# A deformable-convolution block: projections a strip earlier, evictions and convolution before a distance, y positions before offsets

### Which function is being tuned?

```python
xd = relu(group_norm(conv1x1(x, w1), g1, b1))        # 128 -> 32 channels
offset1 = conv3x3(xd, w_off)                         # 18 maps: (dy, dx) of 9 taps
out1 = deform_conv(xd, offset1, w_def)               # bilinear samples at the moved taps, 32 -> 32
out = out1 + xd
out = relu(group_norm(conv1x1(out, w3), g3, b3)) + x # 32 -> 128 channels
```

### What was edited?

It changes the order in which three engines issue the work of a window, not the work. ScalarE makes both evictions of a window's fifth strip before the distance that stood between them, and keeps the projections in strips 0 and 1 in place of 1 and 2. TensorE projects in strips 0 and 1, issues the y positions before the offsets of strip 3, and convolves before the x positions of the unit three ahead. VectorE adds before the last two split steps, and sums in strips 1 and 2.

```diff
--- before.py
+++ after.py
@@ -917,15 +917,18 @@
                 for u in range(UNITS):
                     w, i = divmod(u, STRIPS)
                     evict(u, 0)
+                    if i == STRIPS - 1:
+                        evict(u, 1)
                     if u + 2 < UNITS:
                         distance(u + 2, 1)
-                    evict(u, 1)
+                    if i < STRIPS - 1:
+                        evict(u, 1)
                     if u + 2 < UNITS:
                         px_read(u + 2, 1)
                         for half in range(2):
                             hat(u + 2, half)
-                    if w and i in (1, 2):
-                        keep(w - 1, i - 1)
+                    if w and i in (0, 1):
+                        keep(w - 1, i)
                     if u + 3 < UNITS:
                         distance(u + 3, 0)
                         px_read(u + 3, 0)
@@ -1055,18 +1058,18 @@
                     fill(u)
                     if u + 2 < UNITS:
                         positions_x(u + 2, 1)
+                    if w and i in (0, 1):
+                        project(w - 1, i)
+                    if u + 2 < UNITS:
+                        positions_y(u + 2)
                     if i == 3 and w + 2 <= LAST:
                         offsets(w + 2)
-                    elif w and i in (1, 2):
-                        project(w - 1, i - 1)
-                    if u + 2 < UNITS:
-                        positions_y(u + 2)
-                    if u + 3 < UNITS:
-                        positions_x(u + 3, 0)
                     if i == STRIPS - 1 and w < LAST:
                         need(evicted, PAIRS * (u + 1))
                         need(side_drained, side_number("conv", w) - 1)
                         convolve(w, range(WROWS)).then_inc(side_filled, 1)
+                    if u + 3 < UNITS:
+                        positions_x(u + 3, 0)
 
                 for u in range(AHEAD):
                     unit(u)
@@ -1163,12 +1166,12 @@
                 for u in range(UNITS):
                     w, i = divmod(u, STRIPS)
                     if i == 0 and w:
+                        add(w - 1)
                         if w + 1 <= LAST:
                             split(w + 1, 4)
                             split(w + 1, 5)
-                        add(w - 1)
-                    elif i in (2, 3) and w:
-                        summed(w - 1, i - 2)
+                    elif i in (1, 2) and w:
+                        summed(w - 1, i - 1)
                     elif i == 4 and w + 2 <= LAST:
                         split(w + 2, 2)
                         split(w + 2, 3)
```

### Where does the old version spend its time?

The page is one execution under the profiler, slowest core; times in us unless marked ns, Lnnn a source line. Parts: engine busy times, 40 slices in busy tenths (PEclk is TensorE's granted clock), DMA queues, the critical chain, the costliest instruction groups (busy, mean ns, idle before and its releaser), DMA issues. The chain is left out here.

```text
span 453.7 us, 19446 instructions; the slowest of 8 cores (441.5 to 453.7 us)
## 1 busy us (share of the span) xinstructions
PE 331.5 (73%) x8816; PEld 186.0 (41%) x8816; DVE 242.3 (53%) x532; ACT 195.4 (43%) x335; POOL 39.1 (9%) x60
## 2 busy tenths in 40 slices
PE   0585888979887977387898878988898877775300
PEld 0132434434332435255455454554654645444000
DVE  1141756656783754427656586475955854240281
ACT  1030231413306045445666757557476574451170
POOL 4000000000001300101111111021110211000000
PEclk9896998989999887789999998899989995889655
DMA  7999999997002332213131230322310131300037
GB/s 224 322 327 324 333 320 328 331 328 246 3 10 72 83 78 68 55 24 81 23 98 48 59 86 20 87 64 54 72 32 7 32 80 24 72 5 3 5 114 256
DMA packets 29749, 54.38 MB, mean 120 GB/s; under 512 B 13360, under 2 KB 15920, under 8 KB 29568
## 3 DMA queue, kind: packets, MB, share of 16 engines
q1 hardware_dynamic: 29168, 53.07, 39.7%
q10 hardware_dynamic: 432, 0.37, 0.3%
q0 software_dynamic: 96, 0.20, 0.1%
HBM read 40.71 MB, written 5.96 MB: 103 GB/s over the span
## 5 line engine op out<-in xcount | busy, mean ns | idle before, releaser
L1141 DVE SCALAR_TENSOR_TENSOR hats<-ps_py,hats 128x504 f32<-128x504 f32 (+1 forms) x160 | 90.9, 630 | 101.3 <-ACT hats L890 66.6
L1011 PE MATMUL ps_taps<-hats,xt 32*32 32x168 f32 (+5 forms) x5760 | 114.8, 327 | 26.3 <-issue 12.1
L1011 PEld LDWEIGHTS ps_taps<-hats,xt 32*32 32x32 f32 x5760 | 89.9, 108 | 47.6 <-issue 38.3
L897 ACT ACTIVATE samples<-ps_taps 128x672 f32<-128x672 f32 (+1 forms) x80 | 54.5, 684 | 95.1 <-PE ps_taps L1011 95.1
L878 ACT ACTIVATE dist<-ps_px,neg 128x504 f32<-128x504 f32 (+1 forms) x80 | 51.5, 643 | 23.2 <-PE ps_px L979 21.0
L890 ACT ACTIVATE hats<-dist,one 128x504 f32<-128x504 f32 (+1 forms) x80 | 50.3, 686 | 0.4
L864 POOL TENSOR_TENSOR xt<-xt 128x224 f32<-128x224 f32 x40 | 31.3, 786 | 210.2 <-DVE xt L1101 199.1
L394 PE MATMUL ps_y<-xr,w_in 128*32 128x480 f32 x256 | 36.9, 663 | 14.7 <-DMA xr<-in_x 13.3
L979 PE MATMUL ps_px<-rows,selb 32*128 32x504 bf16 (+1 forms) x80 | 30.5, 382 | 17.8 <-ACTq L883 16.1
L527 DVE BATCH_NORM_STATS2 y2stat<-ps_y 128x6 f32<-128x480 f32 x32 | 20.7, 656 | 29.9 <-PE ps_y L394 29.3
L326 ACT ACTIVATE xd<-ps_y 128x256 f32<-128x256 f32 x16 | 6.2, 386 | 55.9 <-PE ps_y L403 55.8
(11 more groups left out here) (198 smaller groups left out, 347.6 us busy)
## 6 DMA issues: line engine op xcount, KB each, us to landing
xr<-in_x SPq DMA_DIRECT2D x16, 1920.0 KB, 21.8
shared<-xd SPq DMA_DIRECT2D x93, 66.0 KB, 2.0
out<-hh SPq DMA_DIRECT2D x16, 256.0 KB, 3.9
xres<-in_xown SPq DMA_DIRECT2D x10, 256.0 KB, 3.9
offset_rows<-parts SPq DMA_DIRECT2D x32, 54.0 KB
others<-in_patches SPq DMA_DIRECT2D x1, 1536.0 KB, 17.5
shared<-in_xown SPq DMA_DIRECT2D x6, 256.0 KB, 4.4
rows<-offset_rows SPq DMA_DIRECT2D x32, 35.4 KB
```

The costliest lines, as they stand in the source:

```text
L897: nc.scalar.activation(samples[:, 2 * pair:2 * pair + 2, :, first:first + p], ps_s[:, 2 * pair:2 * pair + 2, 0:WROWS * K * p].rearrange("p ...
L1011: mm = nc.tensor.matmul(ps_s[IC * j:IC * j + IC, g, lo * p:(hi + 1) * p], xt[own, row, t, part], taps[n][own, 2 * lo + r + 1:2 * hi + r + ...
L1141: nc.vector.scalar_tensor_tensor(hats_of(u)[:, m, own], ps_py[:, half, 0:n], 0.0, hats_of(u)[:, 0, own], towards, ALU.mult).then_inc(tilt_ ...
```

### How long did it take before?

| | |
|---|---|
| time, median of 3 runs | 457.93 us (457.13 to 461.72) |
| span of the profiled execution, slowest core (core 4) | 453.7 us |
| spans of the 8 cores | 441.5 to 453.7 us |
| mean granted TensorE clock, core 4 | 0.887 |
| PE busy / DVE busy / ACT busy | 331.5 (73%) / 242.3 (53%) / 195.4 us (43%) |
| PE matmul of `fill`, L1011 | 114.8 us, x5760 |
| ACT eviction L897 / distance L878 / hats L890 | 54.5 / 51.5 / 50.3 us, mean 684 / 643 / 686 ns |
| DVE tilts L1141 | 90.9 us, mean 630 ns |
| PE positions L979, x / y, mean of one | 382 / 376 ns |

### What did the forecast say?

No single engine was taken to bound phase 2's window loop: TensorE and ScalarE take turns, and the convolution's wait for the drained bank ends the fifth strip. Sum: 457.9 - 4.0 + 0.6 = 454.5 us, range 452.0 to 457.6.

### What happened to the run time?

The kernel now needs 1.0% less time.

The changed kernel took 453.18 us (median of 20 runs), the kernel before 459.00 us (median of 20, the runs taken beside it). The ratio is 0.9898, with a 95% interval of 0.9863 to 0.9932. That is 4.7 us less, between 3.1 and 6.3 us. Measured once more on another chip, the ratio was 0.9881 (0.9857 to 0.9905). The times are medians of all runs, while the ratios and their intervals compare only runs in which no die of the chip ran slower than usual, so a ratio can differ a little from that of the two times beside it.

The account below looks back on a forecast made before the run.

Parts of the forecast that it names:

- The chain: Fifth strip of each phase 2 window: reduction releases the convolution, second eviction next in line; moving both starts it 0.9 us sooner.
- the x position that now stands behind the convolution: Between the convolution and the next fill: one x position now stands there and costs 0.3 us a window.
- The step that missed: the projections: Projections moved a strip forward in phase 2 windows: they fill waits that are there; counted as nothing.
- the way to slower that the prediction feared most: First strip: projection waits for the addition, its copy delays the next distance; 1.5 us a window, about 464 us; chance 0.10.
- The term for the clock: TensorE's granted clock in the window loop: a denser TensorE may draw more spells of lower clock; 0.6 us taken off the gain.
- the prediction's terms: Phase 2 windows: about 0.6 us gained in each of six and 0.35 us in the seventh, 4.0 us in all; clock takes back 0.6.

### Why was the prediction right, and the step of it that missed?

The forecast was 454.5 us from 457.9 us, a gain of 3.4 us; measured were 453.18 us against 459.00 us, a ratio of 0.9898 (0.9863 to 0.9932), which is a gain of 4.7 us (3.1 to 6.3).

**The main cause.** In the fifth strip of each window the convolution starts 3.16 us after the fill instead of 4.03, and the next fill follows it after 3.07 us instead of 2.76: a window at TensorE's full clock is 27.55 us instead of 28.10. Three orders make this together: the y positions ahead of the offsets, both evictions ahead of the distance, and the convolution ahead of the x position. With only the y positions put back behind the offsets, the kernel took 1.0053 of the time before; with only the distance put back between the evictions 1.0087; with only the x position put back ahead of the convolution 1.0081. Their windows at the full clock were 28.4, 27.9 to 28.2 and 28.0 to 28.2 us, against 28.10 before and 27.55 with all three. (These three kept the earlier projections, and with them the loss of clock told of below: in 24, 26 and 31 of 40 windows the fill of strip 3 was slow. No run left out one of the orders with the projections in their old place.) With all three kept and the projections put back where they were, it took 0.9887 (0.9840 to 0.9934), the whole gain.

**The chain was read rightly.** The prediction said that the reduction of the offsets (the last drain of the bank) releases the convolution, that the second eviction stands just behind it, and that moving only one of them would bring nothing. In the trace after the change the reduction ends at 235.50 us and the evictions at 235.48 us. With the y positions put back the convolution started 4.03 us after the fill, with the distance put back 3.6 us, instead of 3.16. It said that the convolution would start 0.9 us sooner: 0.87. It gave the x position that now stands behind the convolution 0.3 us: 0.31. In the kernel before, that x position lay inside the wait for the reduction and cost nothing; behind both evictions it could not have stayed there, since it waits for the distance. With that x position put back ahead of the convolution, the convolution started 3.92 us after the fill. That third order was needed to keep the gain, and not only a cost of 0.3 us, is more than the prediction said.

**The step that missed: the projections.** The prediction counted nothing for moving them, because the waits that they fill are there. The order is as it said: after the change the addition ended at 240.87 us, TensorE came to the projection at 241.65 us, and the step from the first strip's fill to the next was 4.79 us at the full clock as before. So the way to slower that the prediction feared most, 1.5 us a window from the projection's wait and its copy, did not come about. But the place which they left matters too. With the projections moved alone the kernel took 1.0124 (1.0046 to 1.0201) of the time before, although its full-clock window was as long as before; in the traces its six windows up to the seventh convolution were 2.4 us longer than in the kernel before. In strip 2, without its projection, TensorE was busy 0.85 us of the 3.01 us ahead of the next fill, where it had been 1.73 us of 3.08. After the whole change the fill of strip 3 was slow (over 3.3 us instead of 2.68) in 24 of 40 windows (17 in a second trace), with the projections moved alone in 21, as against 2 before; in one window after the change it ran at a granted clock of 0.50 and took 4.22 us for 2.7. In the kernel before, the slow fills stood in strip 1 (17 of 40), behind strip 0, which then had no projection; the move took those away. So the move alone brought hardly more slow fills than it took away (21 for 19), but dearer ones: the mean step from the fill of strip 3 rose from 6.04 to 6.86 us, while the step from strip 1 fell from 5.27 to 4.79, since behind a slow fill of strip 3 the offsets can be slow too (5.06 us for 2.79 in one window). That the thinner stretch is what lowers the clock is read from this pattern: the slow fills stand in strip 3 in all five kernels with the moved projections, and mostly in strip 1 in the two without. No run filled strip 2 with other matmuls to prove it, and the thin stretch alone does not set the count, which went from 17 to 31 of 40 among the kernels that have it.

On this granted clock of 0.50 bears the Trainium skill, TensorE: Matmul & The Clock Gate, section "Part 1: The HAM clock gate": the array's throttled state is the default, and activity releases it. The same page, section "A second HAM failure mode: psum-queue depth-cycling", tells of short idles between groups of matmuls that make the clock swing between its two levels. The traces here agree: in the window told of, the clock fell from 1.00 to 0.50 in the stretch in which TensorE was busy 0.85 us of 3.01, with idle gaps of at most 1.3 us.

**The term for the clock had the wrong reason.** The prediction took off 0.6 us since a denser TensorE might draw more drops of the clock. The densest kernel, the three orders with the projections put back, had the fewest: 30 of 40 windows at full length, against 20 in the kernel before and 14 and 19 in the two traces of the whole change. Summed over the five windows between the first and the sixth convolution, a core lost 3.2 us to windows above full length before, 4.8 us after the change (4.5 in the second trace) and 1.8 us with the projections put back. Of that, the steps from the fills of strips 1 and 3, where the slow fills stand, make 2.8 us before, 4.1 (3.3) after and 1.2 with the projections put back. So the clock took back about 1.3 us in one trace of the change and 0.5 in the other, around the 0.6 that was forecast, but for another reason. Most of the rest lies in the first of the five windows, in its first fill, which in most cores was longer at a granted clock of 1.00 (up to 3.9 us for 2.7); nothing here shows why.

**How near the sum came, and why that is in part luck.** For the six windows from the first to the seventh convolution the prediction's terms give 2.75 us (five times 0.6, and 0.35, less 0.6). In the traces they took 173.17 us before and 171.30 and 171.03 after, 1.9 and 2.1 us less. The last of these six, for which 0.35 us was forecast, went from 29.4 to 28.8 us in both. Behind the seventh convolution nothing was forecast, and there phase 2 went on for 41.0 us before and 39.7 after, but 41.1 in the second trace. In the first trace the last work of phase 2 so ends at 416.1 us instead of 419.2, mean of the cores, 3.1 us sooner, of which 1.3 us have no counterpart in the prediction. The rest of the 4.7 us is not seen in the traces, but 3.1 us is the lower end of its interval.

**What stays open.** Whether the whole change would be faster without the moved projections: 0.9881 (0.9857 to 0.9905) with them and 0.9887 (0.9840 to 0.9934) without were measured on two chips and cannot be told apart. The traces, one execution of each, speak for it (the six windows up to the seventh convolution took 168.5 us without the move, 171.3 and 171.0 with it), the times neither for nor against. Also open is why the stretch behind the seventh convolution, much of it at the lower clock, came out shorter in the first trace alone.

### What carries over to other kernels?

When two engines reach a gate within half a microsecond of each other, list every step that ends near it: one reorder moves the end only to the next in line, and here three had to move together (0.56 us a window; the whole change gave 1.0% of the kernel), while with one missing the gain was gone (windows of 27.9 to 28.4 us against 28.1 before). Work that lies in a wait costs nothing there, but if what it waits for is moved behind the gate, it must be moved behind it too, and then it costs its own time (0.31 us).

Moving TensorE work from one wait into another is not free even if both waits have room: look at how busy TensorE is left in the stretch it came from, and at the granted clock of the next matmuls. If the clock is blamed for a loss, count in which step of the loop the slow matmuls stand, over all cores; a mean clock (0.887 and 0.873 here) doesn't show it.

### What did the runs show of the hardware that was not expected?

TensorE's clock fell in its thinnest stretch even though the idle gaps that the trace puts in it were no longer than 0.7 and 1.3 us, and a fall cost 1.2 us to 4 us of a 28 us window (27.6 against 28.8 us in the whole change; 28.1 against 32.1 us at worst, with the projections moved alone). A denser loop did not bring more such falls: with the projections in their old place, 10 of 40 windows were above full length in the loop of 27.55 us, 20 of 40 in the loop of 28.10 us. That a denser loop always has fewer is not shown: with the projections moved, 26 and 21 of 40 were in the two traces of the 27.55 us loop, 23 in the loop of 28.10 us.
